# A transformer block with two mixers: the order of the first batch's weight and stack loads

### What does this kernel compute?

```python
x = x + attention(layernorm(x))    # 16 heads of 16, rotary positions, causal softmax
x = x + ffn(layernorm(x))          # silu(x wg) * (x wu), then wd; 768 hidden; weights are int / 127
x = x + rwkv6(layernorm(x))        # token shift, low-rank mixes, decayed linear recurrence, group norm, gate
x = x + ffn(layernorm(x))          # the same FFN weights
```

### What was edited?

In batch 0 SyncE now asks for the three FFN weight moves directly after the stores of the second set of parts, before the second stacks' loads. After it has asked for those it waits until they have landed, and only then asks for all the other weights (`wo`, `bm`, `mw1` and so on), the width flag, and the input again.

```diff
                 parts_store(0, range(4))
                 stack_loads(sp, 0, 0)
                 parts_store(0, range(4, 8))
-                sp.wait_ge(s_ones, 16)
-                stack_loads(sp, 0, 1)
                 sp.wait_ge(s_whole, 3)
                 for k in (0, 1):
                     sp.dma_start(wgu[:, :, HID * k:HID * k + HID].bitcast(f32),
                                  whole[k].rearrange("p (c n) -> p c n", c=NC)).then_inc(s_raw, 16)
                 sp.dma_start(wd[:, :, :].bitcast(f32), whole[2].rearrange("p (m n) -> p m n", m=NM)).then_inc(s_raw, 16)
+                sp.wait_ge(s_ones, 16)
+                stack_loads(sp, 0, 1)
+                sp.wait_ge(stacked[1], 9 * 16)
                 for h in range(2 * HG):
                     at_ = 32 * (h % HG) + DH * (h // HG)
                     load(wo[at_:at_ + DH, :, :], w_at[3].rearrange("(a h d) n -> h d a n", a=NG // 2, d=DH)[h])
```

### What does the profiler show before the change?

How to read it: one execution, slowest core, us unless ns; L and a number is a source line. 1 busy time by engine, 2 the same in 40 slices (tenths; PEclk the granted TensorE clock), 3 DMA queues, 4 the chain that set the end, 5 groups by cost and what they waited for, 6 DMA issues and landing times.

```text
span 3169.0 us, 46787 instructions
## 1 busy us (share of the span) xinstructions
PE 2786.1 (88%) x16704; PEld 1732.4 (55%) x16704; DVE 2412.7 (76%) x4581; ACT 1420.5 (45%) x3073; POOL 1439.7 (45%) x1638
## 2 busy tenths in 40 slices
PE   4598989998899998989889998898988989899898
PEld 2235674366644576345763556635565355753667
DVE  7577887777786787867878678786787868877666
ACT  1373434744256433654336542375513744247342
POOL 2134662445624565244643357334563345623464
PEclk7799999999999999999999999899999999999999
DMA  6500143000520125001340012400124001240000
GB/s 161 123 2 9 33 68 75 2 19 24 84 59 2 31 32 94 29 2 30 49 102 4 1 41 41 102 2 2 40 41 102 2 2 40 41 89 2 8 13 15
DMA packets 80135, 128.00 MB, mean 40 GB/s; under 512 B 12443, under 2 KB 66107, under 8 KB 73707
## 3 DMA queue, kind: packets, MB, share of 16 engines
q1 hardware_dynamic: 76611, 123.71, 19.1%
q10 hardware_dynamic: 3264, 0.79, 0.1%
HBM read 75.08 MB, written 33.65 MB: 34 GB/s over the span
## 4 chain that ended last, share of the span: by engine, by line
PE 51%; DVE 24%; POOL 10%; issue 6%; ACT 4%; DMA 2%; SPq 1%; DVEq 0%; POOLq 0%; ACTq 0%
PE PB L1574 7%; PE PB L1505 6%; PE PB L1489 6%; DVE mxp L1141 6%; PE PB L1475 6%; PE PB L1589 5%; DVE arena L1344 4%; DVE arena L1353 3%; PE PB L1671 3%; POOL rstd L597 2%; PE PB L1765 2%; PE PB L1682 2%; PE PB L1426 2%; POOL hl L700 2%; PE PB L1448 2%
## 5 line engine op out<-in xcount | busy, mean ns | idle before, releaser
L853 ACT ACTIVATE arena<-PB 128x512 f32<-128x512 f32 (+3 forms) x1536 | 658.7, 511 | 403.1 <-PE PB L1489 344.4
L1141 DVE TENSOR_REDUCE mxp<-PB 128x1 f32<-128x512 f32 (+3 forms) x1216 | 723.2, 652 | 144.6 <-PE PB L1478 78.9
L1489 PE MATMUL PB<-arena 99*128 99x512 bf16 (+3 forms) x1536 | 443.9, 335 | 69.7 <-DMA arena<-augT 39.8
L1475 PE MATMUL PB<-arena 96*128 96x512 bf16 (+3 forms) x1536 | 458.2, 340 | 50.0 <-DMA arena<-parts 30.7
L700 POOL TENSOR_TENSOR hl<-arena,hh 128x512 fp32r<-128x512 f32 x192 | 251.8, 1315 | 296.9 <-ACT hh L880 295.3
L1505 PE MATMUL PB<-arena 128*32 128x512 f32 (+3 forms) x3072 | 326.1, 498 | 8.5 <-POOL arena L676 8.5
L1475 PEld LDWEIGHTS PB<-arena 96*128 96x128 bf16 x1536 | 150.7, 99 | 279.0 <-ACT arena L853 95.8
L676 POOL TENSOR_SCALAR_AFFINE_SELECT arena<-arena 128x512 f32<-128x512 f32 x256 | 162.7, 638 | 305.4 <-ACT arena L853 275.6
L1489 PEld LDWEIGHTS PB<-arena 99*128 99x128 bf16 x1536 | 138.7, 98 | 288.2 <-DVE mxp L1141 86.0
L1765 PE MATMUL PB<-arena 128*128 128x128 f32 x1792 | 247.0, 292 | 54.9 <-DVE arena L1344 45.7
L1574 PE MATMUL PB<-xh,wgu 128*128 128x512 f32 x768 | 258.4, 418 | 39.2 <-issue 36.0
(11 more groups left out here) (151 smaller groups left out, 5382.7 us busy)
## 6 DMA issues: line engine op xcount, KB each, us to landing
arena<-parts SPq DMA_DIRECT2D x112, 256.0 KB, 10.6
parts<-arena SPq DMA_DIRECT2D x192, 128.0 KB
arena<-parts SPq DMA_DIRECT2D x16, 768.0 KB, 17.9
arena<-in_x SPq DMA_DIRECT2D x16, 512.0 KB, 7.4
arena<-parts SPq DMA_DIRECT2D x16, 512.0 KB, 19.8
xres<-in_x SPq DMA_DIRECT2D x16, 512.0 KB, 4.8
mix_in<-lora_hi SPq DMA_DIRECT2D x128, 64.0 KB, 2.0
out<-xres SPq DMA_DIRECT2D x16, 512.0 KB, 11.8
```

The source lines that it names most:

```text
L853: act.activation(pt[:, U % 3, h, 0:n], bank(b, "score", t)[:, 0:n], ACT.Exp, scale=DH ** -0.5).then_inc(act_emptied, 1)
L1141: dve.reduce_max(mxp[:, k // 2 % 2, hs[0]:hs[-1] + 1, col:col + 1], bank(b, "max", t)[:, 0:n * len(hs)].rearrange("p (h n) -> p h n", n=n) ...
L1475: last = mm(ps, qst[0:AUG, i // 4, HG * (k // 2) + h, 128 * (i % 4):128 * (i % 4) + 128], kst[0:AUG, s0 // HALF, HG * (k // 2) + h, 0:n], ...
L1489: mm(ps[:, 0:n], kst[0:AUG + 3, j // 4, h, 128 * (j % 4):128 * (j % 4) + 128], qst[0:AUG + 3, f, h, HALF - n:HALF], start=True, stop=True) ...
```

### What were the times without the change?

| what | value |
|---|---|
| time, median of 3 (lowest to highest) | 3179.18 us (3177.82 to 3183.08) |
| profiled execution: its time, its span | 3171.1 us, 3169.0 us |
| busy share PE / DVE / ACT / POOL | 88% / 76% / 45% / 45% |
| mean granted TensorE clock | 0.958 |
| first copy of maxima to `augT` (L1168) | starts at 76.74 us, takes 0.21 us |
| PE busy from 80 to 113 us | 0.0 of 33 us |
| DMA share and rate from 80 to 113 us | 1.04, 215 GB/s |
| weights other than the FFN's asked for (L513) | from 78.90 to 110.8 us |
| PE busy from 113 to 150 us | 34.85 of 37 us |

### What was predicted before the run?

The prediction took TensorE's 33.52 us wait for augT at the start of batch 0 as the only place acted on: 3179.2 - 24.5 + 4 = 3158.7 us, predicted as 3158 us, range 3150 to 3170.

### Faster or slower?

Run time stayed within half a per cent, down by 0.31%.

| kernel | median of its runs | ratio to before, 95% interval |
|---|---|---|
| before | 3182.61 us (20 runs, 3174.65 to 3192.09) | 1 |
| after | 3173.24 us (20 runs, 3166.17 to 3180.51) | 0.9969 [0.9959, 0.9978] |

The kernel after is about 9.9 us faster (3182.6 x 0.0031; the interval gives 7.0 to 13.0 us). Forecast were 3158 us and a range of 3150 to 3170 us.

A forecast was written before the change was run, and what follows sets the result against it.

The forecast's parts named there:

- 24.5 us gained: Start of batch 0: TensorE's scores start near 89 us in place of 113.47 us, 24.5 us gained.
- 4 us given back: Second augT, issued near 101 us beside the tail of the stacks, takes perhaps 4 us later to land.
- what the small transfer costs: First augT of batch 0, leaving at 79 us with a full queue beside it as before, takes 8.6 to 11 us.
- when the moves land: FFN moves, issued about 65 to 67 us behind the last store (landing 70.7 us), land at about 79 us.
- the 8.5 us for the moves on their own: Before: a stack load landed about 96 us, the last move at 104.8 us, so the moves themselves cost about 8.5 us.
- The rival that the prediction named: augT lands with the stack loads near 104 us; 9.5 us minus about 6 us later waits: 3176 us; within 0.2%: 0.05.
- that the stacks and the weights would not stop anything: Second stacks wanted about 126 us, landing about 104 us; other weights, free from about 104 us, wanted far later: no stop.

### Why was the prediction wrong?

**The place and the direction were right.** Before the change TensorE idled 33.52 us for the 12 KB transfer of the row maxima, which ScalarE may issue only when three FFN weight moves have landed. The change lets these land 18.6 us earlier (86.19 against 104.81 us), and the kernel is faster, by 9.9 us with an interval of 7.0 to 13.0 us. The forecast was 24.5 us gained and 4 us given back, 20.5 us net, down to 3158 us; 3173.24 us were measured. The scores were to start near 89 us and started at 106.04 us. Of these 17 us, 7 are the moves (forecast to land at 79 us, landed at 86.19 us) and the rest is the small transfer behind them.

**The step that failed most: what the small transfer costs.** The prediction gave it 8.6 to 11 us, "with a full queue beside it as before". It took 19.80 us and landed with the stack loads that were under way. 8.61 us was its price beside loads of weights and of the input, in small packets, at 190 to 268 GB/s. The stretches before the change, from 105 to 114 us (length, busy us of each engine, granted clock, DMA share, GB/s):

```profile
105.00:110.00 5.00, 0.00 (x0) 0.00 (x0) 0.00 (x0) 0.00 (x0) 0.00 (x0) 0.50 1.14 268
110.00:114.00 4.00, 0.53 (x2) 0.26 (x3) 0.00 (x0) 0.00 (x0) 0.00 (x0) 0.50 0.96 190
```

Beside the stack loads, which ran at 103 to 139 GB/s from 80 to 95 us in packets of 8 KB, none of its 51 packets ran for 10.7 us, and then they were strewn over some 8 us. With the stack loads held back until this transfer had landed, it took 3.27 us, the scores started at 80.8 us in place of 106.0 us, and the kernel took 3157.4 us (ratio 0.9924), some 24 us under the kernel before. So the main cause of the small gain is that the stack loads, asked for right behind the moves, hold up the small transfer: of 18.6 us won at the landing of the moves, 11.2 us (19.80 - 8.61) went into it, and 7.4 us reached TensorE.

The Trainium skill, page "DMA: Bandwidth & Descriptors", section "Issuing engines are not separate DMA queues", says that transfers issued by different engines run on the same 16 DMA engines and interleave. The trace agrees for the second half of the transfer: from 96.9 to 105.2 us ScalarE's 51 packets are strewn among SyncE's. The section "Queues, rings and completion order" of that page has each DMA engine take turns between queues, typically about 9 to 17 descriptors of one before it goes to the next. If a packet of the profile is such a descriptor, 9 to 17 of the stacks' at 0.9 to 1.3 us each make 8 to 22 us, an estimate from that page's figure, and 10.7 us without a packet fit it. Before the change the same transfer got no packet through for 5.8 us (104.81 to 110.56 us) beside packets of some 50 ns, where the same estimate gives under 1 us. So turns of that length do not account for both, and what holds the first packets back is not shown.

**The step that was mis-sized beside it: when the moves land.** The prediction let them run alone from 70.7 us, land at 79 us and have the stacks follow. In the trace the last move took 19.14 us and landed at 86.19 us, because the stacks' loads, asked for from 71.79 us, ran interleaved with it although they were asked for behind it; the first of them landed at about 81 us, ahead of it. With the stack loads held back it landed 10.0 us after its issue, at 76.9 us. So the 8.5 us for the moves on their own were about right (though read from a stack load that landed about 96 us, where the last one landed about 98 us), and what failed is that they would run on their own.

**The rival that the prediction named is what happened, in its first half.** It said that the tiny packets might sit behind the stacks' "many small ones" and land only when the stacks do, near 104 us; they did, at 106 us, though the stacks' packets were large, 8 KB each. Its second half, some 6 us of later waits, did not come: with the other weights held until the stacks had landed, the second transfer of maxima met a queue only just filling and TensorE did not wait for it by more than 0.3 us. So the time came out below its 3176 us. The 4 us that the prediction gave back there were wrong for the kernel after, but with the first transfer out before the stack loads and the second one among them, TensorE did idle 8.31 us at the second.

**The holding back of the other weights** has a small part. Alone, in the old order, it left the start of the scores about where it was (112.7 us against 113.5 us) and gave no lead at the fourth transfer of maxima, though it was timed some 4 us faster (ratio 0.9987 [0.9976, 0.9998]). The new order alone had the start at 107.3 us, and at the fourth transfer of maxima a lead of 4.8 us where both halves together have 6.9 us. In measured time the new order alone gave a ratio of 0.9990 [0.9979, 1.0001], so that the second half may be worth more than those 2.1 us; where more would come from is not shown.

**What was right further on:** that the stacks and the weights would not stop anything in the kernel after. Only with the stack loads held back until the second transfer of maxima had landed, with the start at 80.5 us and the stacks asked for from 95.6 us, did TensorE wait for the stacks, by 5.40 us; that kernel took 3155.7 us.

### What carries over to other kernels?

Price a small transfer by what is under way when it is issued, not by what it took beside other traffic: here the same 12 KB took 2.3 to 3.3 us on a quiet queue, 6.1 to 8.6 us beside weight loads and 12.5 to 21.7 us beside slow stack loads. When a change pulls a gate ahead of a bulk load, check whether the thing behind the gate then falls into that load; if it does, hold the load until the small transfer has landed, as long as the load's own deadline allows (here TensorE had 36 us of other work, from 80.5 to 116.7 us, before it wanted the stacks).

### What did the runs show of the hardware that had not been expected?

- Order of asking was not order of landing on one queue: 768 KB asked for 4.8 us ahead of the stack loads took 19.1 us with them behind it and 10.0 us without, and the first of these loads landed some 5 us ahead of it.
- A transfer from ScalarE's queue got no packet through for 10.7 us after its issue while SyncE's queue was full of the stacks' loads (86.2 to 96.9 us after), and its 51 packets needed until 105.2 us. On a quiet queue the first packet ran 1.4 to 1.5 us after the issue, and all 51 within 0.4 us.
- The DMA engines were at least as busy (share 0.94 to 1.11) at 103 to 139 GB/s with stack loads as at 307 GB/s (share 0.88) with moves from SBUF to SBUF and the last stores of parts: the share alone does not say how quickly a queue drains.
